# The engines' loop over pairs of graphs: eight steps a turn in place of four

### Which function is being tuned?

```python
h = maximum(layernorm(x), 0)                      # x: (128, 128, 256)
q, k, v = split(h @ W_qk.T), h @ W_v.T            # 64, 64 and 256 wide
w = sum((q @ k.T) / 8 * adj, axis=-1)             # one logit per node
x = x + softmax(w, over nodes) * v
h = maximum(layernorm(x), 0)
Xw = h @ Wv + bv
e = leaky_relu(sj[None, :] + si[:, None] + ab)    # sj, si: Xw @ two halves of aw
T = adj * exp(e); T = T / (row_sum(T) + 1e-12)
H = h @ Wk0 + bk0 + (T @ h) @ Wk1 + bk1 + (T @ T @ h) @ Wk2 + bk2
x = x + maximum(H, 0)
```

### What was edited?

A constant TURN = 8 is the number of steps of a turn. The loop now takes pairs 8 to 55 in 6 turns, and pairs 56 to 61 are peeled after it. The buffers stay four deep (RING), and the order of work in a step, the fill and the drain are as they were.

```diff
 RING = 4
+TURN = 8
...
 def over_pairs(eng, pairs, fill, step, drain):
-    lo, hi = 2 * RING, (pairs - 3) // RING * RING
+    lo, hi = TURN, (pairs - 3) // TURN * TURN
     fill([Pair(0, s, pairs, True) for s in range(2 * RING)])
     for s in range(FILL, lo):
         step(Pair(s // RING * RING, s % RING, pairs, True))
-    with eng.Fori(lo // RING, hi // RING) as turn:
-        for j in range(RING):
-            step(Pair(turn * RING, j, pairs, False))
+    with eng.Fori(lo // TURN, hi // TURN) as turn:
+        for j in range(TURN):
+            step(Pair(turn * TURN, j, pairs, False))
     for s in range(hi, pairs - DRAIN):
         step(Pair(hi, s - hi, pairs, True))
     drain([Pair(hi, s - hi, pairs, True) for s in range(pairs - 2 * RING, pairs)])
```

### What does the profiler show before the change?

How to read it: one execution, slowest core, us unless ns; L and a number is a source line. 1 busy time by engine, 2 the same in 40 slices (tenths; PEclk the granted TensorE clock), 3 DMA queues, 4 the chain that set the end, 5 groups by cost and what they waited for, 6 DMA issues and landing times. The chain is left out here.

```text
span 632.8 us, 16303 instructions
## 1 busy us (share of the span) xinstructions
PE 619.7 (98%) x4154; PEld 575.8 (91%) x4154; DVE 548.9 (87%) x2120; ACT 497.3 (79%) x1221; POOL 286.7 (45%) x718
## 2 busy tenths in 40 slices
PE   7899999999999999999999999999999999999995
PEld 7799999999999999999999999999999999999984
DVE  4889898989899899888989889899888989888874
ACT  5888878778778778878878878778878878878772
POOL 3654444444444444444444444444444444443530
PEclk9999999999999999999999999999999999999999
DMA  6223223223223223223223223323223323322101
GB/s 208 68 52 101 83 70 100 83 67 100 83 67 100 83 67 100 83 67 100 83 67 100 83 67 100 83 67 100 83 67 100 84 66 100 86 66 85 51 35 50
DMA packets 88428, 52.18 MB, mean 82 GB/s; under 512 B 37715, under 2 KB 88406, under 8 KB 88406
## 3 DMA queue, kind: packets, MB, share of 16 engines
q1 hardware_dynamic: 88406, 51.93, 29.7%
HBM read 35.00 MB, written 16.78 MB: 82 GB/s over the span
## 5 line engine op out<-in xcount | busy, mean ns | idle before, releaser
L1010 PE MATMUL DD<-w_hi,h_hi 128*128 128x512 f32 x256 | 111.2, 434 | 0.0
L1010 PE MATMUL DD<-w_lo,h_hi 128*128 128x512 f32 x256 | 100.9, 394 | 0.0
L392 POOL TENSOR_TENSOR p_lo<-p2s,p_hi 128x512 fp32r<-128x512 f32 x64 | 78.0, 1219 | 20.2 <-ACT p_hi L548 16.5
L1010 PE MATMUL A<-w_hi,h_hi 128*128 128x384 f32 x256 | 86.1, 336 | 0.8 <-ACT h_hi L494 0.8
L1010 PE MATMUL A<-w_lo,h_hi 128*128 128x384 f32 x256 | 85.8, 335 | 0.0
L1014 PE MATMUL DD<-w_hi,h_lo 128*128 128x512 f32 x256 | 79.6, 392 | 0.0
L1023 PE MATMUL T<-ident,xn 128*128 128x128 f32 x512 | 76.6, 273 | 0.0
L381 POOL TENSOR_TENSOR b<-p2s,e_const 128x2 f32<-128x2 f32 x64 | 12.4, 193 | 141.7 <-ACT p2s L542 141.7
L528 ACT ACTIVATE tt_hi<-T 128x256 fp32r<-128x256 f32 x64 | 24.5, 383 | 63.7 <-PE T L1117 62.9
L477 ACT ACTIVATE xn<-xs,nmr,rstd 128x256 f32<-128x256 f32 x128 | 71.0, 619 | 1.3 <-POOL nmr L353 1.3
L486 ACT ACTIVATE xn<-x1s,nmr,rstd 128x256 f32<-128x256 f32 x128 | 69.2, 591 | 1.5 <-POOL nmr L371 1.5
(11 more groups left out here) (114 smaller groups left out, 1956.2 us busy)
## 6 DMA issues: line engine op xcount, KB each, us to landing
xs<-x_dram SPq DMA_DIRECT2D x64, 256.0 KB, 2.9
adjs<-adj_dram SPq DMA_DIRECT2D x64, 256.0 KB, 2.7
out_dram<-ys SPq DMA_DIRECT2D x64, 256.0 KB, 3.0
wrow<-wcol SPq DMA_DIRECT2D x118, 0.5 KB, 2.0
wsm<-wprob SPq DMA_DIRECT2D x118, 0.5 KB, 2.0
w_f<-w_wk_dram SPq DMA_DIRECT2D x3, 256.0 KB, 5.6
w_f<-wv_t_dram SPq DMA_DIRECT2D x1, 256.0 KB, 2.9
wvt_f<-w1v_t_dram SPq DMA_DIRECT2D x1, 256.0 KB
```

The lines of the kernel that those rows point to most:

```text
L392: pool.tensor_tensor(out=p2_lo[:, r], in0=p2s[:, r, :, 0:D], in1=p2_hi[:, r].bitcast(F32), op=ALU.subtract).then_inc(p2_lo_ready, 1)
L1010: nc.tensor.matmul(out_, h_hi[:, c, g], w[:, c], start=(c == 0 and n == 0), stop=False)
```

### How long did it take before?

| | |
|---|---|
| median of 3 runs | 634.67 us (634.65 to 636.96) |
| the profiled execution | 634.59 us, span 632.8 us |
| TensorE matmuls (PE) busy | 619.7 us, 98% |
| VectorE (DVE) busy | 548.9 us, 87% |
| ScalarE (ACT) busy | 497.3 us, 79% |
| GpSimd (POOL) busy | 286.7 us, 45% |
| bytes moved | 52.18 MB, mean 82 GB/s |

### What did the forecast say?

TensorE was taken to bound the kernel; seven jumps fewer at 0 to 0.01 us plus four moved steps at 0 gave less than 0.1 us of 634.67. Forecast: 634.7 us, 8 times in 10 between 633.4 and 637.8.

### Faster or slower?

The edit cost 2.7% of the run time.

The kernel with eight steps a turn is slower: 652.59 us (650.47 to 654.65, 4 runs) beside 635.82 us for the kernel before (4 runs), a ratio of 1.0268 with a 95% interval of 1.0243 to 1.0294. That is about 17 us, where the forecast was 634.7 us and no change.

The account below looks back on a forecast made before the run.

Parts of the forecast that it names:

- TensorE bounds the loop at 9.47 us a step: In the loop TensorE runs without a gap, one step every 9.47 us, with or without a jump back.
- peeled steps cost the same: Four of the 52 loop pairs move behind the loop, at 9.47 us a step on either side: four times 0.
- the cost of one jump: At a jump back VectorE idles 0.34 us before the edge weights; TensorE loses 0.01 us at most.
- seven jumps fewer: Seven of twelve jumps back go: some 2.4 us back on VectorE, 7 times 0 to 0.01 us on TensorE.
- TensorE doesn't wait for VectorE at a jump: At the jumps back, VectorE's idle time, 4.1 us in all, is not on the path that sets the end.
- The strongest way to the other side: TensorE's doubled body, if fetched again, adds 10 us over five jumps, about 645 us; slower by over 0.5%: chance 0.18.
- the 22 instruction packets of the whole run: Packets moved in the kernel before, fewer than the engines' jumps, so short bodies seem not to be fetched each turn.

### Why was the prediction wrong?

The main cause: with eight steps a turn, VectorE's code is brought in again at each of the five jumps back, five instruction packets a turn where the loop before had none from 110 to 535 us. VectorE stands for 3.1 to 3.5 us there, TensorE waits for it, and the step at the jump takes 12.2 to 12.6 us in place of 9.47 us: 14.4 us over five jumps, of some 17 us measured. With VectorE's loop alone put back to four steps, and eight left on the other engines, the kernel took 636.12 us, as before (ratio 0.9999, 0.9983 to 1.0015); with eight steps on VectorE alone it took 651.55 us.

- The forecast said that TensorE bounds the loop at 9.47 us a step, and that peeled steps cost the same. Both held: the steps without a jump still take 9.47 us, in the loop and in the peeled steps after it.
- It took the cost of one jump for fixed: 0.34 us on VectorE, none on TensorE, and counted seven jumps fewer. This step failed. The cost of a jump changed with the body that it closes: 0.34 us each, twelve times, became about 3.2 us each, five times (16.0 us in all). A row of the old loop's jumps said nothing of the new one's.
- It said that TensorE doesn't wait for VectorE at a jump, so that nothing there is on the path. That was true of 0.34 us only. Of VectorE's five stalls of 3.06 to 3.47 us, TensorE lost 2.72 to 3.15 us, all but some 0.3 us each time. So the slack there is about as long as the old jump, an estimate from these five.
- The strongest way to the other side was that doubled code has to be fetched again at each turn, 645 us. That code is fetched again was right, and slower had the small chance of 0.18. The engine was wrong, and the size came near by luck: it was put on TensorE, at two packets of 1 us for each of five jumps, 10 us, where no row showed the two. TensorE's doubled body cost nothing that shows (its steps stayed at 9.47 us in the run with VectorE's loop put back), and VectorE's cost 14.4 us.
- It read the 22 instruction packets of the whole run rightly, as a sign that the short bodies were not fetched again: none of the 22 came between 110 and 535 us. After the change there were 58.

That the stall is the wait for code, and not the jump's own work, is shown by the run in which the only edit was an instruction that announces the jump: VectorE's idle time at the jumps fell to 0.41 us and less, the packets on the queue of VectorE's code from 45 to 20, with none in the loop from 115 to 520 us, and the kernel took 638.95 us. One stall of 2.72 us was left at the loop's end, where the announced jump isn't taken.

That it hangs on where the loop begins, and not on its length alone, is shown by two runs of the eight-step loop: begun in slot 0, it jumped back at 0.34 us or less and the kernel took 639.82 us, 3.23 us of it a single stall where the loop is entered; begun in slot 100, it stalled five times and took 652.08 us, in a single run. The two differ by 24 packets, 0.20 MB, so some 40 KB came in again for each jump.

A packet on the queue taken for TensorE's was 16 KB here (0.21 MB in 13), one on the queue of VectorE's code 8 KB (0.37 MB in 45). In the changed kernel packets of this queue came in at 156.2, 182.5 and 209.7 us, and VectorE's trace has 129 and 125 instructions between them, its waits and register work counted; the same two stretches of the other four turns have 124 to 132. So one packet stands for some 128 instructions, an estimate from these ten stretches. By this estimate, and if slot 0 begins such a unit, which was not shown, the body of 340 instructions, 372 as they run, lies in three units from slot 0 and is kept, and in four from slot 100 and isn't, where no jump is announced. That the unit is the cause, and why an announced jump keeps the code, is not shown. The place of the loop in the changed kernel itself was not measured.

### What carries over to other kernels?

A longer loop body was no free way to have fewer jumps here: with eight steps on VectorE each jump became a wait for code of 2.96 to 3.54 us in place of some 0.34 us, and as that engine had slack for some 0.3 us, TensorE, which bounds the kernel, lost the rest. In another kernel, look for it as idle time with "issue" as the reason before the first operation of a turn, and for packets on the instruction queues inside the loop; try the change on one engine at a time, and where a long body is wanted, try to announce the jump or to place the loop's start. Here each of these left one stall, of 2.72 us at the loop's end and of 3.23 us at its entry. From which length on a body waits was not shown: 340 instructions waited at each jump in slot 100 and not in slot 0.

### What was not expected of the hardware?

- VectorE's idle time at a jump back has two levels in these runs and nothing between: 0.29 to 0.41 us, or 2.96 to 3.54 us. A stall of the longer kind was also seen once at the end of the loop whose jump was announced (2.72 us) and once where a loop placed in slot 0 is entered (3.23 us); beside each of the two, two packets of the queue of VectorE's code came in (532 to 537 us, 70 to 75 us), so they are taken for waits for code too.
- Where a loop begins, with not one instruction of its body changed, moved this kernel from 639.82 to 652.08 us.
- In three steps a stall cost TensorE more than the wait. In two of the five steps with a jump, with eight steps on VectorE alone, and in the step with the single stall at the loop's entry, its granted clock fell to 0.50 for some 3.4 us behind a wait of 2.08 to 2.13 us; these steps took 13.32 to 13.56 us. The changed kernel's five steps, with its clock at 1.00, took 12.19 to 12.62 us. Waits of 1.95 to 2.38 us stood in the other three steps of the first run, without a fall, so a wait of that length didn't always bring one here.
- ScalarE's body of 262 instructions jumped without a stall that the trace shows: with VectorE's loop alone put back, no instruction packet came in from 130 to 520 us. So a doubled body, of 262 instructions in the place that it has here, cost ScalarE nothing that shows.
